# Moving two attention tiles from the expert stage to the state-space stage, and the scaling of its tokens from Pool to ACT

## The chip, the core and the metric

One NeuronCore of a Trainium2 chip runs the whole program in one launch. The metric is the device time of one execution in microseconds (us). DVE is the vector engine, ACT the scalar engine, Pool the GpSimd engine, PE the tensor engine, SP the engine that issues most DMAs.

## The reference, cut to what matters

Four images of 64 x 64 pixels with 128 channels pass four layers, all in float32. Layer 0 is a deformable attention; layer 1 a focal convolution; layer 2 a bidirectional state-space model (Mamba) and a mixture of eight experts; layer 3 an attention over the image's 4096 tokens and a mixture of 64 experts over all images. Each adds its result to its input. What the change touches is the state-space scan of layer 2, in each of two directions:

```python
def _ssd(xh, dt, A, Bm, Cm):
    ...
    xc, dAc, Bc, Cc = (rc(xdt), rc(dA), rc(Bm), rc(Cm))
    Acs = jnp.cumsum(dAc, axis=2)
    Lmat = jnp.exp(_segsum(dAc.transpose(0, 1, 3, 2)))
    Y_diag = jnp.einsum('bcln,bcsn,bchls,bcshp->bclhp', Cc, Bc, Lmat, xc)
    decay_st = jnp.exp(Acs[:, :, -1:, :] - Acs)
    states = jnp.einsum('bcln,bclh,bclhp->bchpn', Bc, decay_st, xc)
    ...
```

For the state that a chunk hands on, each token's 256 values (4 heads of 64) are scaled by one factor per head, `decay_st` times `dt`, and multiplied with B.

## The kernel before, in words

**Order of the work.** Layer 0 prepares each image and leaves a table of keys and values in memory. Its attention gathers rows from that table, tile by tile (a tile is 128 pixels; an image has 32), and is spread beside other work by the class `Attend` (L552). While images 0, 1 and 2 run through layers 1 to 3, the 32 tiles of the following image are handled beside them. `BESIDE` (L2525) says how many in each of four stages: layer 1, state space (`layer2_mamba`, L1259), experts (`layer2_experts`, L1726), attention (`layer3_attention`): 10, 8, 4, 10. The fourth image runs at the end without tiles, by the same functions; its names carry a "z" (`l2az_`). The stages end with a barrier of all engines.

**A tile** is two halves of four places each; `share` (L592) spreads the places of a stage over its steps by rounding, and the state-space stage gives 3/45 of 64 steps' weight to a stretch ahead of its loop. In each place Pool issues 4 or 5 of the half's 18 gathers (L640, 128 rows each) for the half that comes next; in one step it issues the thirds of all its places in turn (L1565 to L1575). DVE does a quarter of the half's arithmetic (`vector`, L655): part 0 multiplies the gathered keys by the query (L674, waits until all 18 gathers of the half have landed), part 1 sums them to logits (L677 to L685), part 2 takes ACT's exponentials, weighs the corners and multiplies the values (L690, L695), part 3 sums (L701; at the end of a tile also L706 and L712). ACT takes the exponentials (L721) in its turn for part 1. SP loads a tile's record and stores its result.

**The state-space loop** has 64 steps, both directions in turn, each with 128 tokens. The order on each engine is written out by hand; the engines meet by semaphores only.

- PE, turn n: `turn_bc(n+1)`, `project_x(n+2)` (the convolution as eight matmul instructions, L1360), `score(n+1)`, `turn_y(n-1)` (L1404, waits for DVE's gated y), `project_z`, `segments`, `outputs(n)` (waits for M), `states(n)` (L1398, waits for the scaled tokens `xdec`), `project_out(n-1)`.
- ACT, turn n: `copy_bc(n+1)`, `make_steps(n+3)` (L1476), `activate_x(n+2)` (the tanh, L1482), then the tiles' exponentials for the places of step n-1, `copy_y`, `square`, `activate_z`, `exponentials(n+2)`, `keep_hidden(n-1)` (L1514, waits for `project_out`).
- Pool, step n: gathers of the first third, then `weigh_scores(n+1)` (M, L1560, waits for DVE's masked scores), the second third, `scale_x(n+1)` (L1553, makes `xdec`), the last third.
- DVE, step n: `finish(n-1)` (y, L1656 to L1665, and the state, L1668), `mask_scores(n+1)` (L1646), `make_x(n+2)` (L1635, waits for the tanh), the places of step n, `make_z(n+2)` (L1640).

The expert stage has 32 steps after a stretch that normalises the tokens and makes the router's gates. Per step PE multiplies by eight experts (L1776), ACT scales four of the products (L1845) and DVE the other four (L1935) and adds PE's sum of ACT's part (L1945); the tile's exponentials stand in ACT's turn behind its scaling.

Of the kernel before, what the change touches and what calls it, by code (L numbers as in the profile page):

```python
# [17 lines left out]
ACT = mybir.ActivationFunctionType  # L18
ALU = mybir.AluOpType
# [4 lines left out]
P = 128  # L24
# [1228 lines left out]
NH, HD, DS = 4, 64, 64  # L1253
DI = NH * HD
# [4 lines left out]
def layer2_mamba(nc, xt, w, mark, more):  # L1259
# [3 lines left out]
    with ExitStack() as stack:  # L1263
# [15 lines left out]
        decay = s.sb("decay", [P, 2, 3, T, NH])  # L1279
        squares, rms = s.sb("squares", [P, 2, T]), s.sb("rms", [P, 2, T])  # L1280
        tanh_x, tanh_z = s.sb("tanh_x", [P, CONV]), s.sb("tanh_z", [P, DI])
        xbc, gate_z = [s.sb(f"xbc{n}", [P, CONV]) for n in range(4)], [s.sb(f"gate_z{n}", [P, DI]) for n in range(4)]
        xdec = [s.sb(f"xdec{n}", [P, DI]) for n in range(2)]
# [12 lines left out]
        S = {n: s.sem(n) for n in names}  # L1296
# [8 lines left out]
        STEPS = [(n % 2, n // 2 if n % 2 == 0 else T - 1 - n // 2) for n in range(2 * T)]  # L1305
        END = 2 * T
        inside = lambda n: 0 <= n < END
# [4 lines left out]
        h = T // LOADS  # L1312
# [125 lines left out]
        @block.scalar  # L1438
        def _(act):
            def after(name, count):  # L1440
                if count > 0:
                    act.wait_ge(S[name], count)

            def copy_x(n):
                after("x_turned", n + 1)
                nc.scalar.activation(xT[:, KC - 1 + n * BANK:KC - 1 + (n + 1) * BANK], (ps_x, ps_z)[n % 2][:], ACT.Identity, bias=1.0
                                     ).then_inc(S["x_copied"], 1)

            for n in range(LOADS):
                after("var_ready", n + 1)  # L1450
                nc.scalar.activation(rstd[:, n * h:(n + 1) * h], rstd[:, n * h:(n + 1) * h], ACT.Sqrt).then_inc(S["std_ready"], 1)
                if n:
                    copy_x(2 * n - 2)
                    copy_x(2 * n - 1)
            copy_x(NB - 2)
            copy_x(NB - 1)
            act.wait_ge(S["consts"], NC)
            nc.scalar.activation(a_log[:], a_log[:], ACT.Exp).then_inc(S["soft_ready"], 1)
            spare = [ps_y, ps_s, ps_bc, ps_t]
            for k, (weights, _) in enumerate(to_center):  # L1460
                after("to_center", k + 1)
                nc.scalar.copy(weights, spare[k % 4][:, 0:weights.shape[-1]]).then_inc(S["centered"], 1)
            for place in first_places:
                more.scalar(act, *place)
            after("abs_ready", 1)
            nc.scalar.activation(soft[:], soft[:], ACT.Exp, scale=-1.0).then_inc(S["soft_ready"], 1)
            after("soft_ready", 2)
            nc.scalar.activation(soft[:], soft[:], ACT.Ln, bias=1.0).then_inc(S["soft_ready"], 1)
            after("dA_ready", 1)
            nc.scalar.activation(log_dt[:], log_dt[:], ACT.Ln, scale=0.5).then_inc(S["log_ready"], 1)  # L1470

            def make_steps(n):
                d, t = STEPS[n]
                after("seg_made", n - 1)
                for h in range(NH):
                    ins = nc.scalar.activation(steps_[n % 2][:, h, :], upto[:, d, :], ACT.Copy, scale=dA[:, d, t, h:h + 1])  # L1476
                ins.then_inc(S["steps_made"], 1)

            def activate_x(n):
                after("projected_x", n + 1)  # L1480
                after("xbc_made", n)
                nc.scalar.activation(tanh_x[:], ps_x[:, 0:CONV], ACT.Tanh, scale=0.5).then_inc(S["tanh_x_made"], 1)  # L1482

            def activate_z(n):
                after("projected_z", n + 1)
                nc.scalar.activation(tanh_z[:], ps_z[:, 0:DI], ACT.Tanh, scale=0.5).then_inc(S["tanh_z_made"], 1)

            def exponentials(n):
                d, t = STEPS[n]
                after("seg_made", n + 1)  # L1490
                after("M_made", n - 1)
                for h in range(NH):
                    ins = nc.scalar.activation(L[n % 2][:, h, :], ps_seg[:, h * P:(h + 1) * P], ACT.Exp, bias=log_dt[:, d, t, h:h + 1])
                ins.then_inc(S["L_made"], 1)

            def copy_bc(n):
                after("turned_bc", n + 1)
                after("y_made", n - 1)
                nc.scalar.copy(bcT[n % 2][:].rearrange("p a l -> p (a l)"), ps_bc[0:DS, 0:2 * P]).then_inc(S["bcT_made"], 1)

            def copy_y(n):
                after("turned_y", n + 1)
                after("out_made", n - 1)
                nc.scalar.copy(ygT[n % 2][:].rearrange("p a l -> p (a l)"), ps_t[:, 0:DI]).then_inc(S["ygT_made"], 1)

            def square(n):
                d, t = STEPS[n]
                after("y_gated", n + 1)
                nc.scalar.activation(scrap[n % 2][:], y[n % 2][:], ACT.Square, accum_out=squares[:, d, t:t + 1]).then_inc(S["squared"], 1)

            def keep_hidden(n):
                d, t = STEPS[n]
                after("out_made", n + 1)
                nc.scalar.copy(hidden[d][:, t, :], ps_o).then_inc(S["hidden_kept"], 1)  # L1514

            after("cum_ready", 1)
            for d, bank in ((0, ps_y), (1, ps_s)):
                ins = nc.scalar.activation(decay[:, d].rearrange("p k t h -> p (k t h)"), bank[:, 0:3 * P], ACT.Exp)
            ins.then_inc(S["decay_ready"], 1)
            for n in range(-3, END + 1):  # L1520
                if inside(n + 1):
                    copy_bc(n + 1)
                if inside(n + 3):
                    make_steps(n + 3)
                if inside(n + 2):
                    activate_x(n + 2)
                if inside(n - 1):
                    for place in beside[n - 1]:
                        more.scalar(act, *place)
                    copy_y(n - 1)  # L1530
                    square(n - 1)
                if inside(n + 2):
                    activate_z(n + 2)
                    exponentials(n + 2)
                if inside(n - 1):
                    keep_hidden(n - 1)
            after("rms_in", 1)
            nc.scalar.activation(rms[:], rms[:], ACT.Sqrt).then_inc(S["rms_out"], 1)

        def heads(ap):  # L1540
            return ap.rearrange("p (h c) -> p h c", h=NH)

        @block.gpsimd
        def _(pool):
            def after(name, count):
                if count > 0:
                    pool.wait_ge(S[name], count)

            def scale_x(n):
                d, t = STEPS[n]  # L1550
                after("xbc_made", n + 1)
                after("states_made", n - 1)
                nc.gpsimd.tensor_tensor(heads(xdec[n % 2][:]), heads(xbc[n % 4][:, 0:DI]),  # L1553
                                        decay[:, d, 1, t, :].unsqueeze(2).to_broadcast([P, NH, HD]), ALU.mult).then_inc(S["xdec_made"], 1)

            def weigh_scores(n):
                after("L_made", n + 1)
                after("cb_masked", n + 1)
                after("y_made", n - 1)
                nc.gpsimd.tensor_tensor(M[n % 2][:], L[n % 2][:], cb[n % 2][:].unsqueeze(1).to_broadcast([P, NH, P]), ALU.mult  # L1560
                                        ).then_inc(S["M_made"], 1)

            for place in first_places:
                for third in range(3):
                    more.pool(pool, *place, third)  # L1565
            after("tables_ready", 1)
            for n in range(-1, END):
                for third in range(3):
                    if inside(n):
                        for place in beside[n]:  # L1570
                            more.pool(pool, *place, third)
                    if third == 0 and inside(n + 1):
                        weigh_scores(n + 1)
                    if third == 1 and inside(n + 1):
                        scale_x(n + 1)  # L1575

        @block.vector
        def _(dve):
# [943 lines left out]

BESIDE = (10, 8, 4, 10)  # L2525

INPUTS = (("l0", layer0_inputs), ("l1", layer1_inputs), ("l2a", layer2_mamba_inputs), ("l2f", layer2_experts_inputs),
          ("l3f", layer3_experts_inputs), ("c", lambda i: shape_tables()))
# [66 lines left out]
```

## Time and profile before

| | us |
|---|---|
| three runs, median (lowest to highest) | 9609.03 (9601.75 to 9615.11) |
| the profiled execution | 9607.76 |
| its span, first to last instruction | 9605.7 |
| busy in the span: PE / DVE / Pool / ACT | 7489.5 / 5636.4 / 4997.8 / 3120.4 |
| one image's state-space loop, of three with tiles | 508 |
| the last image's state-space loop, without tiles | 492 |
| one image's expert stage with tiles | 211.6 |
| the last image's expert stage, without tiles | 150.2 |

### The profile page before, as it was taken

What the parts mean: (1) busy time and instruction counts of PE and PEld (TensorE: products, weight loads), DVE (VectorE), ACT (ScalarE), POOL (GpSimd) and SP (SyncE); (2) the same over time, 40 slices, a digit from 0 to 9 for tenths busy, and PEclk for the clock granted to TensorE, in tenths of its full rate; (3) what the DMA queues carried; (4) which work ended last, traced back from release to release, by engine and by line L of the source; (5) the groups of instructions that cost most, each with busy time, mean ns of one, the idle gap of its engine ahead of it and who ended that gap; (6) DMA issues with size and microseconds to landing.
All of it is one profiled execution on the core that took longest, in us unless ns stands there. A gap on an engine that the chain in (4) does not pass through costs nothing. (4 is left out here: it accounts for less than half of the span.)

```text
span 9605.7 us, 93366 instructions
## 1 busy us (share of the span) xinstructions
PE 7489.5 (78%) x25776; PEld 4085.9 (43%) x25776; DVE 5636.4 (59%) x10210; ACT 3120.4 (32%) x9061; POOL 4997.8 (52%) x5164
## 2 busy tenths in 40 slices
PE   8182828267897897769968968698798989889687
PEld 3131313123564443236644423465443456544377
DVE  3466666556798754668986546699855135530331
ACT  3122222121453343115524411354243125534320
POOL 0577777667576674766766747576576002200000
PEclk9596969588898898879979979798799989989855
DMA  1435353634222333432223334222234100000135
GB/s 31 141 106 175 105 174 106 180 104 128 75 76 78 95 110 107 142 108 67 77 88 97 110 107 144 84 77 73 88 108 123 39 19 1 3 1 1 45 106 140
DMA packets 584448, 873.86 MB, mean 91 GB/s; under 512 B 231312, under 2 KB 408504, under 8 KB 580352
## 3 DMA queue, kind: packets, MB, share of 16 engines
q0 software_dynamic: 222912, 609.00, 20.7%
q1 hardware_dynamic: 344384, 250.57, 8.9%
q10 hardware_dynamic: 16640, 8.39, 0.3%
q8 instruction: 209, 3.42, 0.1%
q14 instruction: 303, 2.48, 0.1%
HBM read 781.67 MB, written 85.93 MB: 90 GB/s over the span
## 5 line engine op out<-in xcount | busy, mean ns | idle before, releaser
L640 POOL DMA_INDIRECT att_got<-table,att_rec x4626 | 4462.6, 965 | 2258.1 <-issue 1284.4
L701 DVE TENSOR_REDUCE att_raw<-att_prod 128x64 f32<-128x2304 f32 x256 | 1049.7, 4100 | 26.9
L674 DVE TENSOR_TENSOR att_prod<-att_got,att_ps 128x2304 f32<-128x2304 f32 x256 | 653.5, 2553 | 659.3 <-DMA att_got<-table,att_rec 635.5
L968 PE MATMUL l_ring<-l_img,l_taps 128*128 128x512 f32 (+2 forms) x2160 | 827.7, 620 | 247.9 <-DMA l_taps<-in_l_phase_taps_dram 158.1
L2013 PE MATMUL l3a_ps_s<-l3a_xT 128*128 128x512 f32 x1536 | 792.5, 598 | 25.6 <-PEq L2012 25.6
L2026 PE MATMUL l3a_ps_o<-l3a_E,l3a_xn 128*128 128x512 f32 x1536 | 784.9, 593 | 0.0
L2061 ACT ACTIVATE l3a_E<-l3a_ps_s,l3a_shift 128x512 f32<-128x512 f32 x768 | 527.5, 687 | 601.8 <-ACTq L2060 601.4
L695 DVE TENSOR_TENSOR att_prod<-att_got,att_ps 128x2304 f32<-128x2304 f32 x256 | 653.7, 2554 | 25.3 <-DVE att_ps L690 3.1
L677 DVE TENSOR_REDUCE att_dots<-att_prod 128x72 f32<-128x2304 f32 x256 | 653.1, 2551 | 6.8
L968 PEld LDWEIGHTS l_ring<-l_img,l_taps 128*128 128x128 f32 (+2 forms) x2160 | 344.4, 194 | 731.2 <-issue 540.7
L721 ACT ACTIVATE att_prob<-att_logit,att_top 128x9 f32<-128x9 f32 x512 | 149.9, 295 | 1357.1 <-ACTq L718 1356.4
L690 DVE TENSOR_TENSOR att_ps<-att_rec,att_prob 128x72 f32<-128x72 f32 x256 | 98.4, 384 | 804.9 <-DVEq L689 802.3
L1360 PE MATMUL l2a_ps_x<-l2a_w_conv,l2a_xT 128*128 128x384 f32 x1536 | 532.4, 490 | 5.3 <-DVE l2a_decay L1630 5.3
L1560 POOL TENSOR_TENSOR l2az_M<-l2az_L,l2az_cb 128x512 f32<-128x512 f32 x64 | 81.4, 1271 | 734.8 <-DVE l2az_cb L1646 734.8
L2013 PEld LDWEIGHTS l3a_ps_s<-l3a_xT 128*128 128x128 f32 x1536 | 292.2, 192 | 402.7 <-issue 402.7
L2026 PEld LDWEIGHTS l3a_ps_o<-l3a_E,l3a_xn 128*128 128x128 f32 x1536 | 290.4, 190 | 372.6 <-issue 372.6
L271 PE MATMUL l0b_ps<-l0b_rec,l0b_v_img 128*128 128x512 f32 x864 | 384.8, 607 | 19.5 <-ACT l0b_k_img L347 19.4
L1560 POOL TENSOR_TENSOR l2a_M<-l2a_L,l2a_cb 128x512 f32<-128x512 f32 x192 | 245.5, 1278 | 252.5 <-DVE l2a_cb L1646 170.6
L1360 PEld LDWEIGHTS l2a_ps_x<-l2a_w_conv,l2a_xT 128*128 128x128 f32 x1536 | 279.3, 192 | 161.2 <-DVE l2a_decay L1630 6.2
L280 PE MATMUL l0b_ps<-l0b_ident,l0b_xt 128*128 128x128 f32 x96 | 20.1, 383 | 382.2 <-DMA l0b_w_shift<-in_l_b_off_dram 380.8
L2013 PE MATMUL l3az_ps_s<-l3az_xT 128*128 128x512 f32 x512 | 263.5, 597 | 8.6 <-PEq L2012 8.6
L2100 DVE TENSOR_REDUCE l3az_total<-l3az_sums 128x32 f32<-128x256 f32 x1 | 0.6, 603 | 455.7 <-DVEq L2099 455.7
(771 smaller groups left out, 13449.7 us busy)
## 6 DMA issues: line engine op xcount, KB each, us to landing
att_got<-table,att_rec POOLq DMA_INDIRECT x4644
l3m_w<-in_l3f_weight_dram SPq DMA_DIRECT2D x32, 1024.0 KB, 7.1
table<-l0b_xt SPq DMA_DIRECT2D x96, 256.0 KB, 5.2
att_rec<-records SPq DMA_DIRECT2D x129, 154.0 KB, 2.4
l_taps<-in_l_phase_taps_dram SPq DMA_DIRECT2D x12, 1344.0 KB, 6.5
records<-l0b_rec SPq DMA_DIRECT2D x12, 1232.0 KB, 12.9
l_taps<-in_l_phase_taps_dram SPq DMA_DIRECT2D x12, 960.0 KB, 5.3
table<-l0a_xt SPq DMA_DIRECT2D x32, 256.0 KB, 3.9
```

The lines of the kernel that those rows point to most:

```text
L271: ins = nc.tensor.matmul(ps[n % 2][:], diag[:, tap, :], area[:, y:y + ROWS, xx:xx + W], start=(tap == 0), stop=(tap == K2 - 1))
L640: pool.indirect_dma_start(self.got[half][:, at, :], None, self.table, bass.IndirectOffsetOnAxis(ap=self.rec[k][:, row:row + 1].bitcast(U32 ...
L674: nc.vector.tensor_tensor(by_group, keys, q.unsqueeze(2).to_broadcast([P, 2, 4 * K2, HC]), ALU.mult).then_inc(self.scored, 1)
L677: nc.vector.tensor_reduce(self.dots[:], self.prod[:], AX.X, ALU.add).then_inc(self.scored, 1)
L695: nc.vector.tensor_tensor(self.prod[:], cells[:, :, HC:], self.coef.unsqueeze(2).to_broadcast([P, 4 * n, HC]), ALU.mult).then_inc(self.wei ...
L701: nc.vector.tensor_reduce(raw, by_group.rearrange("p g n f -> p g f n"), AX.X, ALU.add).then_inc(self.weighted, 1)
L968: return nc.tensor.matmul(banks[half][:], taps[m % 2][part, block_row * k + i, :], img[level % 2][part, g, y:y + HALF, xx:xx + W], start=s ...
L1360: ins = nc.tensor.matmul(ps_x[:, 0:CONV], xT[:, at:at + P], w_conv[:, d, i, :], start=(i == 0), stop=(i == KC - 1))
L1560: nc.gpsimd.tensor_tensor(M[n % 2][:], L[n % 2][:], cb[n % 2][:].unsqueeze(1).to_broadcast([P, NH, P]), ALU.mult).then_inc(S["M_made"], 1)
L2013: nc.tensor.matmul(ps_s[m % 4][:], xT[:, m * P:(m + 1) * P], xT[:, n * BANK:(n + 1) * BANK], start=True, stop=True).then_inc(S["s_ready"], 1)
L2026: ins = nc.tensor.matmul(ps_o[:], xn[:, m, :], E[m % 4][:], start=(m == 0), stop=(m == T - 1))
L2061: nc.scalar.activation(E[m % 4][:], ps_s[m % 4][:], ACT.Exp, bias=shift[:], accum_out=sums[:, n, m:m + 1]).then_inc(S["act_chain"], 1)
```

## The change

Two tiles move from the expert stage to the state-space stage, so that these get 2 and 10 instead of 4 and 8. In the state-space stage `scale_x` moves from Pool (one multiplication of 128x256 in the second third of a step) to the end of ACT's turn, as four scaled copies of 128x64, one for each head. ACT waits for the decay tables ahead of its loop. The last image uses the new `scale_x` too, as it runs the same function.

```diff
+            def scale_x(n):
+                d, t = STEPS[n]
+                after("xbc_made", n + 1)
+                after("states_made", n - 1)
+                for h in range(NH):
+                    part = slice(h * HD, (h + 1) * HD)
+                    ins = nc.scalar.activation(xdec[n % 2][:, part], xbc[n % 4][:, part], ACT.Copy, scale=decay[:, d, 1, t, h:h + 1])
+                ins.then_inc(S["xdec_made"], 1)
...
+            after("tables_ready", 1)
             for n in range(-3, END + 1):
...
                 if inside(n - 1):
                     keep_hidden(n - 1)
+                if inside(n + 1):
+                    scale_x(n + 1)
...
-            def scale_x(n):
-                d, t = STEPS[n]
-                after("xbc_made", n + 1)
-                after("states_made", n - 1)
-                nc.gpsimd.tensor_tensor(heads(xdec[n % 2][:]), heads(xbc[n % 4][:, 0:DI]),
-                                        decay[:, d, 1, t, :].unsqueeze(2).to_broadcast([P, NH, HD]), ALU.mult).then_inc(S["xdec_made"], 1)
...
                     if third == 0 and inside(n + 1):
                         weigh_scores(n + 1)
-                    if third == 1 and inside(n + 1):
-                        scale_x(n + 1)
...
-BESIDE = (10, 8, 4, 10)
+BESIDE = (10, 10, 2, 10)
```

## Rows read from the trace of the kernel before

**Rows 1.** Windows by stage: stretch, length, busy PE PEld DVE ACT POOL, clock, DMA share, GB/s.

```profile
2433.00:2490.00 57.00, 35.06 (x134) 27.43 (x134) 39.54 (x142) 16.46 (x35) 21.36 (x18) 0.59 0.29 98
2490.00:2998.00 508.00, 491.81 (x2176) 309.68 (x2176) 457.92 (x1173) 293.36 (x1023) 381.47 (x398) 0.98 0.24 74
3017.00:3228.60 211.60, 150.92 (x576) 92.59 (x576) 179.56 (x362) 52.01 (x182) 136.75 (x144) 0.78 0.32 97
7880.00:8372.00 492.00, 487.41 (x2176) 307.61 (x2176) 261.92 (x1029) 285.19 (x961) 117.91 (x128) 0.99 0.00 1
8391.30:8541.50 150.20, 131.18 (x576) 83.08 (x576) 81.62 (x286) 47.83 (x150) 0.00 (x0) 0.87 0.02 5
```

**Rows 2.** Timeline, all engines, state-space loop: start, length, engine, line, [idle before <-releaser].

```profile
2697.60 4.15 DVE L701 TENSOR_REDUCE att_raw<-att_prod 128x64 f32<-128x2304 f32 x1
...
2701.90 0.42 DVE L1640 SCALAR_TENSOR_TENSOR l2a_gate_z<-l2a_tanh_z,l2a_ps_z 128x256 f32<-128x256 f32 x1 [0.15 <-DVEq L704]
2702.08 0.95 POOL L640 DMA_INDIRECT att_got<-table,att_rec  x1 [0.30 <-issue]
...
2703.33 0.95 POOL L640 DMA_INDIRECT att_got<-table,att_rec  x1 [0.30 <-issue]
...
2705.13 0.27 DVE L1646 TENSOR_TENSOR l2a_cb<-l2a_ps_bc,l2a_quarter 128x128 f32<-128x128 f32 x1
...
2705.54 1.27 POOL L1560 TENSOR_TENSOR l2a_M<-l2a_L,l2a_cb 128x512 f32<-128x512 f32 x1 [1.27 <-issue]
...
2705.79 2.54 DVE L674 TENSOR_TENSOR att_prod<-att_got,att_ps 128x2304 f32<-128x2304 f32 x1
...
2708.25 0.41 DVE L1640 SCALAR_TENSOR_TENSOR l2a_gate_z<-l2a_tanh_z,l2a_ps_z 128x256 f32<-128x256 f32 x1
...
2708.96 2.75 PE L1360 MATMUL l2a_ps_x<-l2a_w_conv,l2a_xT 128*128 128x384 f32 x8
...
2712.16 0.29 DVE L1646 TENSOR_TENSOR l2a_cb<-l2a_ps_bc,l2a_quarter 128x128 f32<-128x128 f32 x1 [0.62 <-PE l2a_ps_bc L1383]
...
2712.83 2.55 DVE L677 TENSOR_REDUCE att_dots<-att_prod 128x72 f32<-128x2304 f32 x1
...
2715.41 0.59 DVE L680 TENSOR_TENSOR att_dots<-att_dots,att_rec 128x72 f32<-128x72 f32 x1
...
2716.50 0.41 DVE L1640 SCALAR_TENSOR_TENSOR l2a_gate_z<-l2a_tanh_z,l2a_ps_z 128x256 f32<-128x256 f32 x1
...
2716.52 2.75 PE L1360 MATMUL l2a_ps_x<-l2a_w_conv,l2a_xT 128*128 128x384 f32 x8
...
2719.30 0.49 ACT L1482 ACTIVATE l2a_tanh_x<-l2a_ps_x 128x384 f32<-128x384 f32 x1 [1.04 <-PE l2a_ps_x L1360]
...
2720.50 1.11 DVE L690 TENSOR_TENSOR att_ps<-att_rec,att_prob 128x72 f32<-128x72 f32 x1
...
2724.47 0.42 DVE L1640 SCALAR_TENSOR_TENSOR l2a_gate_z<-l2a_tanh_z,l2a_ps_z 128x256 f32<-128x256 f32 x1 [0.15 <-DVE att_prod L695]
```

**Rows 3.** Waits in the state-space loop, 2490 to 2998 us: us in total, times, longest.

```profile
ACT l2a_tanh_x L1482 <- PE l2a_ps_x L1360: 67.8, 64, 2.9
...
PE l2a_ps_t L1404 <- DVE l2a_y L1665: 12.8, 17, 2.1
```

**Rows 4.** Timeline of PE in the expert stage, part 1 beside it.

```profile
3167.33 0.76 PE L1783 MATMUL l2f_ps_tr<-l2f_b_e,l2f_gT 8*128 8x128 f32 x2 [3.55 <-ACT l2f_scaled L1845]
```

**Rows 5.** Windows of 2 us behind that wait; the third number from the end is the clock.

```profile
3168.00:3170.00 2.00, 2.00 (x10) 1.98 (x10) 0.28 (x1) 0.22 (x1) 1.39 (x3) 0.50 0.25 78
...
3172.00:3174.00 2.00, 2.00 (x5) 0.44 (x3) 1.76 (x3) 0.45 (x2) 0.95 (x1) 0.56 0.53 161
3174.00:3176.00 2.00, 2.00 (x12) 1.52 (x12) 1.73 (x5) 0.69 (x3) 1.49 (x2) 1.00 0.26 76
```

**Rows 6.** Groups by line, state-space loop: busy us, mean ns of one, idle before.

```profile
L1476 ACT ACTIVATE l2a_steps<-l2a_upto,l2a_dA 128x128 f32<-128x128 f32 x256 | 81.6, 393 | 0.0
```

**Rows 7.** Line 680 in the expert stage: ns of one, min/median/max.

```profile
L680 DVE TENSOR_TENSOR att_dots<-att_dots,att_rec x8: 232/233/247, 3041.7 to 3212.1; 128x72 f32<-128x72 f32 x8
```

More of the change, by code:

```diff
@@ L1536, in _ @@
                     keep_hidden(n - 1)
+                if inside(n + 1):
+                    scale_x(n + 1)
             after("rms_in", 1)
             nc.scalar.activation(rms[:], rms[:], ACT.Sqrt).then_inc(S["rms_out"], 1)
-        def heads(ap):
-            return ap.rearrange("p (h c) -> p h c", h=NH)
         @block.gpsimd
```

## The prediction

> **What bounds the kernel now.** The profiled execution took 9607.76 us (span 9605.7 us); the median of the runs shown is 9609.03 us, 1.3 us more, so sums are made against 9607.8 and read as they stand. Two stages and the last image matter, so I read the busy time by stage first [rows 1]. In the main loop of the state-space stage, 508 us, PE is busy 491.8 us and DVE 457.9. The same loop for the last image, which has no attention tiles beside it, takes 492 us, with DVE at 261.9. So PE bounds it, and eight tiles cost 16 us there. The expert stage takes 211.6 us with four tiles and 150.2 without: the tiles cost 61 us, and no engine is full (DVE 179.6, PE 150.9).
>
> Then one state-space step in the order of time [rows 2]. PE starts its convolution matmuls every 7.56 us (2708.96 to 2716.52), with next to no gaps. On DVE a step is its own work plus one place of a tile (an eighth of it). From one L1640 at 2708.25 to the place after it at 2712.83 is 4.58 us, 0.62 of it waiting, so DVE's own work is 3.96 us. The places take 2.46 us (part 0, 2705.79 to 2708.25), 3.67 (part 1, 2712.83 to 2716.50), 3.97 (part 2, 2720.50 to 2724.47) and 4.30 (part 3, 2697.60 to 2701.90). PE's next step needs DVE's y in its middle (turn_y, L1404) and cannot pass it, so a step is free of stalls only while its place takes at most 7.56 - 3.96 = 3.60 us. Parts 1 to 3 exceed that by 0.07, 0.37 and 0.70 us; a short part 0 gives almost nothing back, since DVE then waits for PE (the 0.62 us). Fifteen half tiles lie in the loop: 15 x 1.14 = 17 us, and the loop is indeed 16 us longer than without tiles; PE's own waits for y are 12.8 us in 17 places [rows 3]. This stage has no room on DVE.
>
> **What two more tiles cost in the state-space loop.** Ten tiles are 80 places instead of 64: 5 go to the start, 75 to the 64 steps, where 60 lay. Today four steps have none and none has two; then eleven steps have two, by the rounding in share(): parts 3 and 0 (steps 2, 26, 43), 2 and 3 (8, 32, 49), 1 and 2 (14, 55), 0 and 1 (20, 37, 61).
>
> DVE's lateness in those: 3+0 is 6.76 - 3.60 = 3.2 us, three times 9.5; 2+3 is 4.7, 14.0; 1+2 is 3.7, twice 7.3; 0+1, with a part 1 of 3.3 (below), 2.2, 6.5. Together 37 us. Left as singles are 13 parts 3 and 14 parts 2: 9.1 + 5.2 = 14 us, for 17 today. So DVE alone makes the loop 492 + 37 + 14 = 543, +35 us. As a check: a place is (457.9 - 261.9)/60 = 3.27 us of DVE, 15 more are 49 us in a loop with 50 us of idle DVE, much of it filling and draining.
>
> Waits that two places in one step bring:
> - Parts 1 and 2: part 2 needs ACT's exponentials, which stand in ACT's next turn behind the tanh of the step after. Part 1 begun at 2712.83 would be done at 2716.1; the next tanh is at 2719.30 and L690 could start at 2720.5 [rows 2]. A wait of 4.4 us, less most of the 1.11 us that L690 takes beside Pool's multiplication, which it then misses: 3.5 us, twice, 7 us. Bounds 0 and 9.
> - Parts 3 and 0: part 0 reads gathers that Pool issues in the same step, mostly behind M (L1560), which waits for DVE's mask (2705.13, then 2705.54). Gathers come 1.25 us apart (2702.08, 2703.33). Behind M five of them, now interleaved with the next place's, lie up to the last one needed: 0.4 + 1.4 + 6.3 = 8.1 us after the mask starts, and 9.4 if M comes late (M and six gathers take 8.9 us, a step 7.6); DVE arrives after 0.2 + 0.5 + 4.3 = 5.0. Landing takes at most 2.8 us (the gather ends at 2703.03, part 0 starts at 2705.79 without waiting). So 3 to 7 us; I take 4.5, the nearer to the row that shows no wait, three times: 13.5 us.
> - The clock: an expert step shows what a stall of this length does. PE waited 3.55 us [rows 4], then ran about 6 us at a granted 0.50, which is the 1.2 GHz level, before 1.00 (2.4 GHz) came back [rows 5]. At half rate 6 us lose 3. Eight doubles (all but 0+1) stall by 3.7 us or more with their waits; PE filled 97% of the loop, so most is lost. I take 2.5 each, 20 us; bounds 0 and 11 x 3 = 33.
>
> The Trainium skill (TensorE: Matmul & The Clock Gate, HAM oscillation) says that a kernel whose matmul groups are parted by waits falls back to the slow clock at every group. By that rule all eleven doubles would pay, 33 us; the trace agrees for 3.55 us, and no row here shows a shorter stall doing it in this loop (mean clock 0.98).
>
> The loop: 35 + 7 + 13.5 + 20 = **+75.5 us** per image (bounds +7, if everything DVE gains by overlap were absorbed, and +100). The fifth place at the stage's start, a part 0 on DVE ahead of the decay tables: +2.5 us (bounds 0 and 2.5).
>
> **The move of the scaling to ACT.** Pool loses 64 multiplications of 0.6 us a stage. Without that it would be past its limit: 75 places x 4.5 gathers x 1.25 us is 422, and 64 x 1.4 for M is 90, 512 us; inside the longer loop it keeps up. ACT gains 256 copies of 128x64. Its nearest row, 128x128 with a scale, takes 81.6/256 = 0.32 us [rows 6], so four of half the width cost 0.6 to 1.3 us a step; I take 1.1, nearer the top, as short copies are mostly fixed cost. They stand at the end of ACT's turn; ahead of the next tanh ACT waits 67.8/64 = 1.06 us [rows 3]. So they are hidden; if that cover were gone the tanh would be late by up to 0.3 us. 0 us (bounds -6 and +8 an image). The products are needed by `states`, late in PE's next turn, some 5 us on. The gain side: L680 took 0.59 us beside Pool's work [rows 2], 0.233 in the expert stage [rows 7]; that is the 3.3 above, and single parts 1 lay at the limit anyway.
>
> The Trainium skill (GPSIMD Engine Reference, Specifications) says that Pool shares its SBUF interfaces with DVE and contends with DVE instructions that read two SBUF inputs. By it every such instruction would gain from a quieter Pool, at most 19 x 0.36 = 7 us an image; M, the longer one, stays.
>
> In the last image the same loop is PE's (487.4 of 492 us): 0, bounds 0 and 64 x 0.2.
>
> **What the expert stage gives back.** Its tiles cost 61 us; with half of them a proportional share is 31 us, all is 61. Sixteen places are 16 x 3.27 = 52 us of DVE on top of 81.6: 134 in 150 us. They stand two to three steps apart, so each has slack behind it, unlike now, where they follow each other. Three at the start run while the router's logits are made; three parts 1 still hold ACT for about 1 us. I take 150 + 10 = 160, **-52 us**, nearer the stage without tiles because the sum fits into it (bounds -31 and -61). With the two tiles go 72 gathers, two record loads and two stores; Pool and SP have room in both stages.
>
> **Sum.** Three images: 3 x (75.5 + 2.5 - 52) = +78; the last image 0. 9607.8 + 78 = **9686 us**, +0.8%. Less than 0.2% (19 us) can't be told from no change.
>
> **Rivals.**
> - *Lateness is absorbed* (faster): PE runs on while DVE finishes a double step, and the next steps catch up. Then the loop is DVE's 457.9 + 49 = 507 plus some 8 to fill and drain, 515 us, and 3 x (7 + 2.5 - 52) = -127: 9481. For it: four buffers of xbc, DVE idle for 50 us. Against: turn_y stands in the middle of PE's turn, and today's 16 us are what no absorption gives. It decides if PE's stalls grow by less than 49 us an image; a partial form ends between 9481 and 9590. Chance 0.20.
> - *Only DVE's time moves* (about the same): neither clock nor gathers cost much, at most one of them in part. 3 x (42 + 2.5 - 52) = -22: 9586, with a few us of either 9590 to 9625. Chance 0.14.
> - *Every stall slows the clock*, the rule above (slower): 33 instead of 20, +39: 9725. Against it: 17 waits for y up to 2.1 us leave the clock at 0.98. Chance 0.10.
> - *ACT is late*: at 0.39 us a copy the tanh slips by 0.5 us and the singles lose 8 us an image, +24: 9710. Chance 0.05.
> - The forecast: 0.51.
>
> Faster 0.20, same 0.14, slower 0.66. The range takes in the second rival, the edge of the first, the two slower ones and the upper bounds of the waits (+7 us for gathers, three times three): 9575 to 9770.
>
> **What would show it.** Right: the state-space loop at 575 to 590 us, PE waiting for L1665 before L1404 eleven times an image by 2 to 9 us, the granted clock of the loop near 0.93, DVE waiting for att_got three times, L690 late twice, and the expert stage near 160 us. Wrong: a loop under 550 us, or experts still over 175.

## The result, and the profile after

The changed kernel takes 9682.17 us (median of 4 runs), the kernel before 9605.39 us beside it: a ratio of 1.008, 95% interval 1.0065 to 1.0095, so 77 us or 0.8% slower. The profiled execution took 9678.7 us (span 9676.9), 3.5 us below the median; the differences below are against the profile of before.

Windows by stage of the changed kernel, with the columns of [rows 1]: the first stretch of the state-space stage, its loop, the expert stage, the loop of the last image.

```profile
2436.00:2493.00 57.00, 33.04 (x145) 26.25 (x143) 45.03 (x154) 16.66 (x36) 24.84 (x22) 0.62 0.32 108
2493.00:3079.00 586.00, 516.69 (x2176) 324.74 (x2176) 501.84 (x1210) 353.96 (x1294) 405.76 (x402) 0.92 0.26 80
3098.00:3255.60 157.60, 132.03 (x576) 83.31 (x576) 129.92 (x325) 50.07 (x166) 68.61 (x72) 0.86 0.22 67
7948.00:8445.00 497.00, 491.53 (x2176) 310.19 (x2176) 262.26 (x1031) 344.02 (x1218) 81.56 (x64) 0.98 0.00 1
```

Against [rows 1] the loop is 586 us instead of 508 (+78) and the experts 157.6 instead of 211.6 (-54). With a gain of 54 us in the experts of every image, and loops that grew by 78 us in the first two images and by 73 in the third, the three images are 24, 24 and 19 us longer; with 3.5 us in the last image that is nearly all of the 71.2 us by which the profiled spans differ. In the first image's loop PE is busy 24.9 us longer with the same 2176 instructions, at a granted clock of 0.92 instead of 0.98. That is one part of the reading; the waits have the other.

Waits in the loop of the changed kernel, 2493 to 3079 us (us in total, times, longest).

```profile
PE l2a_ps_t L1404 <- DVE l2a_y L1665: 65.2, 27, 8.7
...
DVE att_prod L674 <- DMA att_got<-table,att_rec: 16.6, 4, 5.8
DVE att_ps L690 <- DVEq L689: 8.5, 2, 4.3
ACT l2a_tanh_x L1482 <- PE l2a_ps_x L1360: 7.9, 7, 2.0
```

PE waits 52.4 us longer for y than in [rows 3] (65.2 against 12.8): with the 24.9 of the slower clock that is 77 of the 78 us. Two waits of DVE are new, one for gathers and one for ACT's exponentials (L689 is the wait ahead of L690). ACT's slack of 67.8 us before the tanh is down to 7.9: the scaling sits in it.

The eleven double steps in the timeline of PE, each with its idle time before turn_y:

```profile
2539.14 0.48 PE L1404 MATMUL l2a_ps_t<-l2a_ident,l2a_y 128*128 128x128 f32 x1 [8.74 <-DVE l2a_y L1665]
...
2592.78 0.46 PE L1404 MATMUL l2a_ps_t<-l2a_ident,l2a_y 128*128 128x128 f32 x1 [3.52 <-DVE l2a_y L1665]
...
2646.68 0.48 PE L1404 MATMUL l2a_ps_t<-l2a_ident,l2a_y 128*128 128x128 f32 x1 [6.51 <-DVE l2a_y L1665]
...
2696.60 0.33 PE L1404 MATMUL l2a_ps_t<-l2a_ident,l2a_y 128*128 128x128 f32 x1 [2.19 <-DVE l2a_y L1665]
...
2752.34 0.48 PE L1404 MATMUL l2a_ps_t<-l2a_ident,l2a_y 128*128 128x128 f32 x1 [8.40 <-DVE l2a_y L1665]
...
2803.70 0.33 PE L1404 MATMUL l2a_ps_t<-l2a_ident,l2a_y 128*128 128x128 f32 x1 [3.12 <-DVE l2a_y L1665]
...
2849.82 0.33 PE L1404 MATMUL l2a_ps_t<-l2a_ident,l2a_y 128*128 128x128 f32 x1 [2.67 <-DVE l2a_y L1665]
...
2904.79 0.47 PE L1404 MATMUL l2a_ps_t<-l2a_ident,l2a_y 128*128 128x128 f32 x1 [8.59 <-DVE l2a_y L1665]
...
2958.22 0.47 PE L1404 MATMUL l2a_ps_t<-l2a_ident,l2a_y 128*128 128x128 f32 x1 [3.51 <-DVE l2a_y L1665]
...
3012.03 0.48 PE L1404 MATMUL l2a_ps_t<-l2a_ident,l2a_y 128*128 128x128 f32 x1 [6.54 <-DVE l2a_y L1665]
...
3061.89 0.48 PE L1404 MATMUL l2a_ps_t<-l2a_ident,l2a_y 128*128 128x128 f32 x1 [3.33 <-DVE l2a_y L1665]
```

In the order of the steps the pairs are 3+0, 2+3, 1+2, 0+1, then 3+0, 2+3, 0+1, then 3+0, 2+3, 1+2, 0+1. The size of the wait goes with the pair: 8.4 to 8.7 us for 3+0, 3.1 to 3.5 for 2+3, 6.5 for 1+2, and 2.2 to 2.7 for 0+1, with 3.3 for the last one, at the loop's end. The matmul behind the wait takes 0.46 to 0.48 us where the clock is down by then and 0.33 where it is not.

The timeline of POOL and DVE in the first of them:

```profile
2532.55 0.94 POOL L640 DMA_INDIRECT att_got<-table,att_rec  x1 [0.30 <-issue]
2533.79 0.95 POOL L640 DMA_INDIRECT att_got<-table,att_rec  x1 [0.30 <-issue]
2534.08 2.55 DVE L674 TENSOR_TENSOR att_prod<-att_got,att_ps 128x2304 f32<-128x2304 f32 x1 [5.15 <-DMA att_got<-table,att_rec]
```

DVE is ready for part 0 at 2528.9 and begins at 2534.08, when the last gather that it needs has landed.

Windows of 3 us of the changed kernel, from about 1 us after the end of that wait and of those of two 0+1 steps; the third number from the end is the clock.

```profile
2540.00:2543.00 3.00, 3.00 (x9) 1.82 (x7) 2.97 (x3) 1.60 (x7) 2.36 (x3) 0.50 0.00 0
...
2697.00:2700.00 3.00, 3.00 (x17) 1.98 (x15) 2.85 (x6) 2.20 (x8) 2.51 (x4) 1.00 0.28 90
...
2850.00:2853.00 3.00, 3.00 (x17) 2.07 (x16) 2.96 (x7) 2.20 (x8) 2.74 (x3) 1.00 0.29 87
```

Behind eight of the doubles, this one among them, PE runs on at 0.50, the 1.2 GHz level (0.50 to 0.59 in such windows); behind two 0+1 steps the clock holds at 1.00. The eleventh lies at the loop's end, where the clock is down in the kernel before, too.

### The profile page after: what moved, and what is told of

The parts are those of the page before. It is cut to its first block and busy times, and to the rows that moved or that the text cites. A ratio compares the mean times of both kernels' runs of the same rounds, so it can differ in the third digit from the quotient of the medians.

```text
span 9676.9 us, 94134 instructions
## 1 busy us (share of the span) xinstructions
PE 7502.8 (78%) x25776; PEld 4101.5 (42%) x25776; DVE 5626.2 (58%) x10210; ACT 3353.9 (35%) x10085; POOL 4845.6 (50%) x4908
## 5 line engine op out<-in xcount | busy, mean ns | idle before, releaser
L690 DVE TENSOR_TENSOR att_ps<-att_rec,att_prob 128x72 f32<-128x72 f32 x256 | 95.0, 371 | 828.3 <-DVEq L689 827.1
L1562 POOL TENSOR_TENSOR l2az_M<-l2az_L,l2az_cb 128x512 f32<-128x512 f32 x64 | 81.6, 1274 | 771.8 <-DVE l2az_cb L1646 771.8
L1562 POOL TENSOR_TENSOR l2a_M<-l2a_L,l2a_cb 128x512 f32<-128x512 f32 x192 | 245.3, 1278 | 277.0 <-issue 209.3
```

## The experiments

**The two parts of the change, each alone.** The first keeps the changed kernel's scaling on ACT and takes the old tiles:

```diff
-BESIDE = (10, 10, 2, 10)
+BESIDE = (10, 8, 4, 10)
```

> Only the scaling goes from Pool to ACT; the tiles stay at 8 in the state-space stage and 4 beside the experts. My theory (scaling hidden in ACT's slack before the next tanh): 9605 us, within 10 us of the kernel before; state-space loop 508 us (single parts 1 lay at the limit, so L680 falling from 0.59 to about 0.25 us gives at most 3 us). Rival that ACT is late: the tanh slips by 0.5 us in steps whose part is 2 or 3, loop 516, 9630 us. Rival that contention with Pool was what held DVE: loop 500, 9580 us. In all cases ACT's wait of the tanh on PE falls from 68 us to under 10.

The second, against the kernel before:

```diff
-BESIDE = (10, 8, 4, 10)
+BESIDE = (10, 10, 2, 10)
```

> Only the two tiles move; the scaling stays on Pool. Pool then has 75 places of 4.5 gathers of 1.25 us, 64 products M of 1.4 us and 64 scalings of 0.6 to 1.1 us: about 563 us in a loop of 586. My theory (the doubles' lateness on DVE, the gather wait and the clock are the cost, and the move to ACT is worth little): 9690 to 9730 us, loop 588 to 600, gathers waited for more often than 4 times an image. Rival that the scaling on ACT is itself part of the cost: faster than the kernel after, about 9660 us. Rival that Pool becomes the bound: loop over 610, above 9750 us.

Measured: 9618.46 us for the scaling alone (ratio 1.0005, 0.9995 to 1.0014) and 9682.06 us for the tiles alone (1.007, 1.0054 to 1.0085). Window of the loop with the scaling alone, in the columns of [rows 1]:

```profile
2509.00:3015.00 506.00, 493.15 (x2176) 310.82 (x2176) 453.04 (x1173) 350.65 (x1279) 341.86 (x334) 0.98 0.24 74
```

Its group by line (busy us, mean ns of one, idle before):

```profile
L1517 ACT ACTIVATE l2a_xdec<-l2a_xbc,l2a_decay 128x64 f32<-128x64 f32 x256 | 68.1, 340 | 0.1
```

Window of the loop with the tiles alone:

```profile
2493.00:3079.00 586.00, 513.39 (x2176) 323.02 (x2176) 502.01 (x1210) 296.55 (x1037) 447.69 (x466) 0.93 0.26 80
```

Its waits there (us in total, times, longest; so in the fences of waits below):

```profile
PE l2a_ps_t L1404 <- DVE l2a_y L1665: 69.2, 24, 10.8
...
DVE att_prod L674 <- DMA att_got<-table,att_rec: 26.1, 7, 8.5
```

The scaling is worth 2 us of the loop and the tiles are the whole loss. The 256 scalings cost ACT 68.1 us, 1.06 a step. With the tiles and Pool's scaling, gathers are waited for 9.5 us longer, and the loop still has the same 586 us: Pool, at 447.7, does not bound it, and I had priced it too high (9690 to 9730).

**All doubles of one kind.** A double is a step with two places. If the cost belongs to the pair, kernels with eleven pairs of one kind must show it eleven times. In each the 75 places stay in the loop, and only which step takes two of them changes:

```diff
+def doubled(steps, part):
+    flat = [place for here in steps for place in here]
+    spare = len(flat) - len(steps)
...
+    starts = [i for i, (_, place) in enumerate(flat[:-1]) if place % 4 == part]
+    twice = {starts[k * len(starts) // spare] for k in range(spare)}
...
         first_places, *beside = more.share(2 * T * 3 / 45, *[1] * (2 * T))
+        beside = doubled(beside, 0)
```

Part 0 begins the pairs in the first kernel, parts 3, 1 and 2 in the others.

> The kernel after with the same 75 places in the loop, but all eleven double steps consist of a part 0 and a part 1 (steps 3, 6, 13, 16, 23, 30, 33, 40, 47, 50, 57). My theory (cost sits in where the places stand: lateness of DVE per double, waits for gathers and for ACT's exponentials, and the clock lost after stalls over 3 us): stalls of 2 to 2.5 us each, no wait for gathers, none for L689, clock near 0.97; loop 492 + 11 x 2.2 + 16 = 532, 530 to 545; 3 x (27 + 0 - 54) = -80, about 9525 us (9510 to 9570), faster than both kernels. Rival that the sum of DVE's work costs and not its placement: loop 586, about 9680 us. Rival that any stall slows the clock: 3 us more per double, loop 565, about 9620 us.

> The kernel after with all eleven doubles made of a part 3 and the part 0 of the next half tile. My theory (lateness 3.2 us, gathers waited for some 5 us, clock 2.5 us in each): loop 492 + 11 x (3.2 + 4.9 + 2.5) + 10 = 619 us, DVE waiting for att_got 11 times for about 5 us, PE waiting for y eleven times for 8 to 9 us, clock near 0.90; about 9780 us. Rival that the sum of DVE's work costs and not its placement: 9680 us. Rival that gathers are late only behind one unlucky M: att_got waited for 3 or 4 times, loop under 590, at most 9690 us.

> The kernel after with all eleven doubles made of parts 1 and 2. Carried over from the two such steps of the kernel after, where PE waited 6.5 us and the clock then fell: eleven stalls of 6.5 us, DVE waiting eleven times for the exponentials (L689) by about 4.3 us, no wait for gathers, clock near 0.92; loop 508 + 11 x 6.5 - 10 + 25 = 595 us (590 to 605), about 9710 us. Rival, that the wait for ACT was an accident of those two steps: L689 waited for less than eight times, stalls under 4 us, loop near 570, about 9630 us.

> The kernel after with all eleven doubles made of parts 2 and 3. My prediction had 4.7 us of lateness for such a step; the kernel after showed 3.1 to 3.5. Theory that the measured 3.4 us holds: eleven stalls of 3.4 us, no wait for gathers or exponentials, the clock falling after each; loop 508 + 11 x 3.4 - 10 + 25 = 560 us (553 to 568), about 9600 us. Rival, by the 4.7 us of the prediction: 575 us, about 9650 us.

Measured: 0+1 9586.22 us (0.9969, 0.9957 to 0.9982); 3+0 9839.43 (1.0223, 1.0201 to 1.0245); 1+2 9704.28 and 2+3 9671.67 (one run each). Window of the loop with 0+1, then its waits for y:

```profile
2494.00:3048.00 554.00, 512.23 (x2176) 320.96 (x2176) 507.91 (x1208) 354.55 (x1293) 406.22 (x402) 0.95 0.28 85
```

```profile
PE l2a_ps_t L1420 <- DVE l2a_y L1681: 37.5, 30, 2.7
```

The same two views with 3+0:

```profile
2500.00:3138.00 638.00, 533.26 (x2176) 335.11 (x2176) 504.82 (x1210) 353.55 (x1295) 406.17 (x402) 0.87 0.24 73
```

```profile
PE l2a_ps_t L1420 <- DVE l2a_y L1681: 100.3, 23, 8.6
...
DVE att_prod L674 <- DMA att_got<-table,att_rec: 59.7, 11, 5.9
```

With 1+2:

```profile
2494.00:3085.00 591.00, 509.85 (x2176) 320.12 (x2176) 495.94 (x1210) 354.43 (x1293) 404.72 (x402) 0.92 0.26 79
```

```profile
PE l2a_ps_t L1420 <- DVE l2a_y L1681: 77.1, 21, 6.5
...
DVE att_ps L690 <- DVEq L689: 45.8, 11, 4.3
```

With 2+3:

```profile
2492.00:3070.00 578.00, 529.25 (x2176) 332.24 (x2176) 497.77 (x1210) 354.41 (x1295) 404.79 (x402) 0.91 0.27 81
```

```profile
PE l2a_ps_t L1420 <- DVE l2a_y L1681: 44.0, 22, 3.9
```

DVE has about the same work in all four (496 to 508 us), and the loop goes from 554 to 638: the sum of the work is not what costs. The gathers are late in every 3+0 and in no 0+1 or 1+2, the exponentials in every 1+2 and in no other. Against the 506 us of the loop with eight tiles a double costs 48/11 = 4.4 us (0+1), 6.5 (2+3), 7.7 (1+2) and 12.0 (3+0). The changed kernel's mix of 3, 3, 2 and 3 of them gives 13.2 + 19.5 + 15.4 + 36 = 84 us; it measured 80. With 3+0 and 2+3 the waits are the expected ones and the loop is 19 and 18 us above mine: the clock took 40 and 36 us of PE (533.26 and 529.25 against 493.15) where I had 27 and 25.

With 0+1 it failed outright: I had the clock near 0.97 and 9525 us. The waits are as expected (37.5 us), but PE is busy 512.2 us, 19 more than with eight tiles. The loop of 554 us lies between my 532 and the rival's 565. Windows of 3 us of that kernel, behind the first two doubles and the ninth:

```profile
2542.00:2545.00 3.00, 3.00 (x8) 1.79 (x8) 2.96 (x7) 1.16 (x4) 2.67 (x3) 0.50 0.29 87
2569.00:2572.00 3.00, 3.00 (x10) 1.94 (x9) 2.85 (x5) 1.90 (x8) 2.63 (x3) 0.53 0.29 87
...
2916.00:2919.00 3.00, 3.00 (x17) 2.07 (x16) 2.86 (x6) 2.19 (x8) 2.52 (x4) 1.00 0.35 109
```

Behind eight of the eleven the clock fell, after waits of 2.15 as of 2.67 us, and behind three it held, after waits of the same two sizes. So the length of the wait does not decide it alone. The second image of the same run has all eleven falling, the third nine.

**Pool's order in a double.** The changed kernel, with the gathers of the first place ahead of those of the second instead of by thirds:

```diff
-                for third in range(3):
-                    if inside(n):
-                        for place in beside[n]:
+                here = beside[n] if inside(n) else []
+                for k, place in enumerate(here or [None]):
+                    for third in range(3):
+                        if place:
```

> The kernel after, but in a double step Pool issues all gathers of the first place before those of the second (M still after the first third of the first). Theory that part 0 behind part 3 waits because the last gathers it needs stand behind those of the next place: DVE's wait for att_got falls from 16.6 us an image to 3 to 9, the three stalls of 8.5 us become 5 to 7, so 6 to 12 us less an image and 9645 to 9665 us. Rival, that those gathers are late because M holds Pool until DVE has masked the scores: no change, 9680 us. A loss would come if the second place's gathers, now later, are missed by the step after: over 9690 us.

Measured: 9666.2 us (1.0063, 1.0048 to 1.0078).

Waits in its loop:

```profile
PE l2a_ps_t L1404 <- DVE l2a_y L1666: 54.6, 24, 6.5
...
DVE att_prod L674 <- DMA att_got<-table,att_rec: 7.1, 5, 2.3
```

The gather wait falls from 16.6 to 7.1 us and PE's from 65.2 to 54.6: the order of issue was the larger part of it. Behind 3+0 PE's waits are down to 5.0 to 5.2 us; behind 2+3 they are up from 3.1 to 3.5 us to 3.9 to 4.3. The loop gives back 3 us in all (583 us in the same marks), because PE is busy 523.9 us: among others it runs at 0.55 in the 3 us from 2839.37, behind a 0+1 step of 2.67 us, where the changed kernel held 1.00. The time is just above the 9645 to 9665 us expected, and the interval overlaps that of the changed kernel, so the time by itself proves no gain.

**One wait in two.** The 0+1 kernel, with the four short instructions of a double's part 1 moved behind that step's y, and their exponentials behind ACT's copy of it:

```diff
...
                 if inside(n - 1):
                     finish(n - 1)
+                    if len(beside[n - 1]) == 2:
+                        more.vector(dve, *beside[n - 1][1], 1)
...
-                    for place in beside[n]:
-                        more.vector(dve, *place)
+                    for k, place in enumerate(beside[n]):
+                        more.vector(dve, *place, 0 if k else None)
```

> The kernel with all doubles of parts 0 and 1, but of a double's part 1 only the long reduction stays ahead of y; the four short instructions behind it (0.7 us) go behind that step's y, and ACT takes their exponentials after it has copied that y. The lateness of DVE is then the same in sum, in two waits of PE instead of one: 1.4 to 2.0 us in the double step and about 1.1 us in the next, instead of 2.15 to 2.7 and 0.4. Theory that a wait drops the clock only from about 2 us on: PE busy falls from 512 to about 495 us a loop, granted clock 0.97, loop 535 to 542, about 9540 us. Rival, that shorter waits drop it too, or that two in a row do: no change, 9575 to 9600 us. Rival, that ACT's later exponentials hold up its copies of y: PE waits for ACT, loop over 560, above 9600 us.

Measured: 9571.59 us (0.9954, 0.994 to 0.9968), the fastest of all, ahead of both kernels.

Window of its loop, and its waits for y:

```profile
2500.00:3046.00 546.00, 501.55 (x2176) 314.99 (x2176) 505.18 (x1209) 354.18 (x1293) 406.81 (x402) 0.97 0.28 86
```

```profile
PE l2a_ps_t L1423 <- DVE l2a_y L1686: 40.4, 38, 1.9
```

PE waits 3 us longer in sum than with 0+1, in waits of at most 1.9 us, and is busy 10.7 us less. That is the clock by itself: about the same lateness in other pieces. It still falls behind four of the seventeen waits of 1.1 to 1.9 us, so PE is 6.6 us busier than expected and the time 30 us above.

**Another taker.** The kernel before, with the experts' two tiles given to the first stage of the loop over the images; in the second run to the last, (10, 8, 2, 12):

```diff
-BESIDE = (10, 8, 4, 10)
+BESIDE = (12, 8, 2, 10)
```

> The kernel before, its scaling on Pool, with the two tiles taken from the experts and given to the first stage (12, 8, 2, 10) instead of the state-space stage. Theory, that the experts give back 54 us whoever takes the tiles and the state-space loop was the wrong taker: experts 156 us, state-space loop 508 as before; the first stage, where ten tiles lie beside it, grows by 20 to 45 us an image, so 3 x (-54 + 20 to 45) = -102 to -27, 9505 to 9580 us. Rival, that any stage pays in full for a tile (27 us each, what the experts give back): 9605 us, the same. Rival, that the first stage is bound by DVE or Pool already: over 60 us an image, above 9620.

> The kernel before, scaling on Pool, with the two tiles given to the last stage of the loop (10, 8, 2, 12). The experts give back 50 us an image as in the other runs. With the first stage the two tiles cost about 97 us. Theory that the last stage is as full as the first: about 100 us more, 9750 us. Rival that it has room for two tiles at what they cost the experts (50 us): 9605 us. Rival that it has idle DVE and Pool for them: under 30 us, 9545 us or less.

Measured: 9753.18 us for the first stage (1.0144, 1.0131 to 1.0158), 9680.73 for the last (1.0071, 1.0055 to 1.0086). Window of the experts with the first stage as taker (second image), then with the last (first image):

```profile
5011.00:5169.00 158.00, 132.25 (x576) 83.39 (x576) 130.39 (x328) 49.91 (x166) 68.48 (x72) 0.86 0.22 67
```

```profile
3025.00:3183.00 158.00, 132.34 (x576) 83.43 (x576) 130.10 (x326) 49.87 (x166) 68.96 (x72) 0.86 0.22 67
```

The experts give back 54 us whoever takes the tiles. So the price of two tiles an image is 54 plus a third of the difference in time: 54 + 146.8/3 = 103 us in the first stage, 54 + 67.7/3 = 77 in the last, 80 in the state-space loop as changed, 40 there with split 0+1 doubles. My guess for the first stage (20 to 45) was far off, and so was its own rival of "over 60" in size; about 100 for the last stage was too high. What binds those two stages was not looked into.

## Why the prediction was right

The forecast was 9686 us, and the mechanism was the one named: DVE late in eleven double steps, two new waits, the clock. That it came within 4 us is in part luck: 2+3 and 1+2 were priced too high and 3+0 and 0+1 too low, the clock's price came from a reading that the runs refute, the first stretch cost nothing, and the last image, put at 0, cost 3.5 us.

- *Experts*, -52: measured -54. Taking the end at which the work still fits into the stage was right.
- *Loop*, +75.5: measured +78 in the first two images, +73 in the third. *PE's waits* were to grow by 37 + 14 - 17 + 7 + 13.5 = 54.5 us; they grew by 52.4. The terms inside are less exact. 3+0 was 3.2 + 4.5 = 7.7 us each and measured 8.4 to 8.7: the gathers were 5.2 to 5.8 late. 2+3 was 4.7 and measured 3.1 to 3.5: I had charged part 2 with L690's 1.11 us of [rows 2], and in that double it takes 0.24, as Pool's M comes only after it; that is 0.87 of the 1.2 to 1.6 us, and the rest was not traced. 1+2 was 7.2 and measured 6.5. 0+1 was 2.2 and measured 2.2 to 3.3.
- *Clock*, +20: measured +24.9 us of PE. I took the eight doubles with long waits, at 2.5 us each, and left the short ones out. In the first image just those eight fell, but the reason was not the length: the 0+1 kernel lost its clock behind eight of eleven short waits. And in the second image of the changed kernel a ninth double falls, the 0+1 step that holds in the first image at 2849.82, after the same wait of 2.67 us:

```profile
4716.81 0.48 PE L1404 MATMUL l2a_ps_t<-l2a_ident,l2a_y 128*128 128x128 f32 x1 [2.67 <-DVE l2a_y L1665]
```

```profile
4717.50:4720.50 3.00, 3.00 (x8) 1.79 (x8) 2.96 (x5) 1.57 (x6) 2.49 (x3) 0.50 0.19 63
```

  The size was a mean of unlike ones. At the prices of the kernels of one kind (last section) the eight make 3 x 3.6 + 3 x 3.3 + 2 x 1.5 = 23.7 us, and PE is busier by 23.5 than with eight tiles (516.7 against 493.2). I had also misread a row. Against the rival I held that 17 waits of up to 2.1 us leave the clock at 0.98, but the three longest stand at the end of the loop of the kernel before, and there the clock falls; the longest wait with 1.00 behind it is 0.93 us:

```profile
2980.92 0.33 PE L1404 MATMUL l2a_ps_t<-l2a_ident,l2a_y 128*128 128x128 f32 x1 [1.47 <-DVE l2a_y L1665]
```

```profile
2978.00:2981.00 3.00, 1.07 (x8) 0.62 (x7) 2.78 (x14) 1.16 (x6) 2.33 (x3) 1.00 0.27 87
...
2984.00:2987.00 3.00, 1.12 (x4) 0.83 (x4) 2.68 (x10) 0.27 (x1) 2.51 (x4) 0.50 0.28 87
```

  Just ahead PE waits 0.46 us for ACT, so this is no clean case, but it does not speak for a clock that stays up. The Trainium skill (TensorE: Matmul & The Clock Gate, HAM oscillation) describes one kernel whose matmul groups are parted by long DMA waits and that falls back to the slow clock at every group; the 3+0, 1+2 and 2+3 kernels agree with it in every double. I had stretched it to waits of any length, the rival at 33 us, and that does not hold: the two 0+1 steps at 1.00 above and the three of the 0+1 kernel kept the clock.
- *First stretch*, +2.5: it did not grow. Part 0 went into DVE's idle time there: the kernel before waits 5.2 us for PE ahead of L1608, the changed one 0.8. I had not read that row; the price was its lower bound, 0.
- *Scaling on ACT*, 0: shown by itself, and 1.06 us a step against 1.1 estimated. L680 did get quicker, 0.51 to 0.23 us on average in the loop, and the loop with eight tiles became 2 us shorter: the gain side of the prediction, inside the bound of 6 us that it gave.
- *The last image*, 0: the loop there takes 497.0 us instead of 493.5 (from the first instruction on the decay tables to the first residual add, 7947.6 to 8444.6). Every kernel with the scaling on ACT has it and none with Pool's; PE is 4.1 us busier there (491.5 against 487.4), and in the last step it waits 1.4 us for ACT's copy (L1499) instead of 0.5.

The rival "Lateness is absorbed" fell: PE's waits grew by 52.4 us, past the 49 at which it was to decide, and the kernels of one kind show no catching up.

## What to carry to other kernels

When work beside a pipelined loop has to be rounded to whole pieces, choose which pieces fall together, not only how many: the same 75 places cost 40 to 132 us a loop. Price a wait of the matmul engine with the clock that it may lose, and where it can't go, cut it in two. A tile's price differs by stage (54 to 103 us for two), so measure what the giver gives back and what the taker takes before moving one.

## What the hardware showed unexpectedly

- What the clock took does not follow the length of the wait. Against 493.2 us of PE with eight tiles, eleven waits of 6.5 us added 16.7 (1.5 each), eleven of 3.1 to 3.9 us 36.1 (3.3 each), eleven of up to 8.6 us 40.1 (3.6 each). Why is open.
- Waits of 2.15 and 2.67 us are followed by 0.50 in most steps and by 1.00 in others of the same loop, and by either in the same step of two images. So neither the length of the wait nor the step decides alone; what else enters was not settled.
- L680 of 128x72 on DVE takes 0.23 us in all 19 places of the changed loop; with the scaling on Pool it took 0.57 to 0.59 in twelve of fifteen. The Trainium skill (GPSIMD Engine Reference, Specifications) has Pool contend with DVE instructions of two SBUF inputs, and that the loss went with Pool's scaling agrees. The order in time shows it less plainly: where the two began together (2584.66 and 2946.71 in the kernel before) L680 took 0.23.
- L690 of 128x72 shows it plainly, beside Pool's M (L1562), which stays:

```profile
2551.63 1.27 POOL L1562 TENSOR_TENSOR l2a_M<-l2a_L,l2a_cb 128x512 f32<-128x512 f32 x1 [5.28 <-issue]
...
2551.99 1.02 DVE L690 TENSOR_TENSOR att_ps<-att_rec,att_prob 128x72 f32<-128x72 f32 x1
...
2582.52 0.24 DVE L690 TENSOR_TENSOR att_ps<-att_rec,att_prob 128x72 f32<-128x72 f32 x1
...
2583.67 1.28 POOL L1562 TENSOR_TENSOR l2a_M<-l2a_L,l2a_cb 128x512 f32<-128x512 f32 x1
```

  In the fourteen places of the changed loop where M runs beside it, L690 takes 1.0 to 1.8 us and ends 0.09 to 0.11 us behind M, however long it had been running; in the five others it takes 0.22 to 0.24. The loop of the kernel before has the same in fourteen and one. M as the cause is read from these times; no run moved it.
